# Transposing a unit's rows two units ahead, and a cast put ahead of a tangent, in an attention kernel with routed experts

## The chip, the cores and the metric

The kernel runs on one core of a Trainium2 chip. The metric is the time of one execution in microseconds (us); of several executions the median stands. A profiled execution gives a trace, and its span runs from the first to the last instruction.

## What is computed

One attention layer over 4096 rows of 256 values, whose result is multiplied by a gate that comes from a layer of 8 experts, of which each row uses two:

```python
xn = layernorm(x)                       # x: 1 x 4096 x 256
q, k, v = xn @ Wq.T + bq, xn @ Wk.T + bk, xn @ Wv.T + bv
qk = q @ k.T
theta = 0.5 + 0.2 * sigmoid(qk) + 0.15 * tanh(qk) + 0.1 * relu(qk)
s = softmax(theta) @ v @ Wo.T + bo
gates = softmax(xn @ gate_w.T + gate_b) # 8 experts
top_gates, top_idx = top_k(gates, 2)
selected = take_along(expert_out(xn), top_idx)
g = silu((selected * top_gates).sum())
out = x + s * g
```

## The kernel before

All matrix products are made of three passes of two-part operands (a high part and the remainder, called hi and lo), which is why ScalarE casts a high part and VectorE or GpSimd then makes the remainder wherever an operand is needed.

The program has three stages. The first normalises the rows, makes values, keys and gates, and scatters each row twice into a scratch in HBM, sorted by expert. The second, at issue here, works on two things at once: the first eight chunks of attention scores (a chunk is 4 tiles of 128 keys against a block of 256 queries), and the experts' products, in 39 units of 256 sorted rows. The third runs the attention of all 16 blocks of queries, in steps of one chunk: scores of chunk s, weighting of an earlier chunk.

Each engine has its own instruction stream, written by hand and tied to the others by counting semaphores. In the second stage, step s of `range(EARLY)` (EARLY is 8) makes the scores of chunk s and then the units listed for it: `UNITS = (0, 0, 0, 0, 0, 8, 8, 23)`, so units 0 to 7 follow the scores of chunk 5, units 8 to 15 those of chunk 6, and units 16 to 38 those of chunk 7.

A unit u passes through the engines as follows.

- SyncE loads its 256 rows into one of three buffers `xr` (`load_unit`, L783), released by the transposes of unit u-3.
- TensorE transposes them by four matmuls with the identity into `ps_t[u % 2]` (`transposes`, L804). These wait for the load, and for the remainder of unit u-2 (`t_lo`), which was read out of the same half of `ps_t`.
- ScalarE casts the high part into `xt2_hi[u % 2]` (`split`, L856). It waits for the transposes and for the experts' matmuls of unit u-2 (`y_ready`), which read the same half.
- VectorE makes the remainder `xt2_lo` (`low`, L908).
- TensorE reads the expert's column from `table` into a register (`col`, L846) and runs twelve matmuls (`experts`, L816) into `ps_y[u % 2]`. They wait for the remainder (`t_lo`) and for the eviction of unit u-2 (`y_out`).
- ScalarE copies the result to `y_sb[u % 2]` (`evict`, L861), waiting for the store of unit u-2, and issues the store (`store_unit`, L865).

On TensorE the order within unit u is: the column's register, the transposes of u+1, the experts of u. On ScalarE it is: split of u+1, eviction and store of u-1, and then what a chunk needs. That is the half tangent of the chunk (`tanh_half`, L753) behind the first unit of a step and its full tangent (`tanh_full`, L757) behind the third; in the last step also a copy of the maxima and four exponentials of chunks 0 to 3 (L898). On VectorE the remainder of u+1 stands ahead of the chunk's work: the running maximum, `add_relu` (L770), `theta` (L775), in step 7 the folded maximum (L987, L989) behind the remainder in unit n = 4 of the step, and its reduction (L992) behind that in n = 6. TensorE transposes the folded maximum ahead of unit n = 5 (L834) and the reduced one ahead of n = 7 (L839).

In the third stage ScalarE does in step s: the half tangent of chunk s, which waits for its scores; the casts that `casts(s)` lists, where the high part of a chunk's exponentials goes to `p_hi` (L1196); the full tangent, which waits for `add_relu`. GpSimd makes the remainder `p_lo` of the cast chunk (L1315), and TensorE weights the values with it (L1123 to L1125). Scores of chunk s wait for `theta` of chunk s-2 (`b_done`). The first step of this stage is s = 8 (EARLY): the scores of chunk 8, and the cast of chunk 0, whose exponential is made in the second stage. In step 9 follow the scores of chunk 9 and the first three tiles of the weighting of chunk 0.

Of the kernel before, what the change touches and what calls it, by code (L numbers as in the profile page):

```python
# [35 lines left out]
NU = 2 * S // UR + E - 1  # L36
# [11 lines left out]
NS = NB * CPB  # L48
# [6 lines left out]
EARLY = 8  # L55
# [33 lines left out]
def build(nc, x, wq, wk, wv, wo_t, small, gate_0, expert_rows, expert_0, bo, out):  # L89
# [6 lines left out]
    with ctx:  # L96
# [157 lines left out]
        with nc.Block() as block:  # L254
# [465 lines left out]
            def units(s):  # L720
                return range(UEND[s] - UNITS[s], UEND[s])
# [75 lines left out]
            @block.tensor  # L797
            def _(pe):
                def transposes(u):
                    pe.wait_ge(xr_loaded[u % XBUF], 16 * (u // XBUF + 1))  # L800
                    after(pe, t_lo, u - 1)
                    for t in range(UT):
                        for k in range(KD):
                            tr = nc.tensor.transpose(ps_t[:, u % 2, k, t * P:(t + 1) * P],  # L804
                                                     xr[:, u % XBUF, t, k * P:(k + 1) * P], ident[:])
                    tr.then_inc(t_ready, 1)

                def experts(u, col):
                    pe.wait_ge(t_lo, u + 1)
                    after(pe, y_out, u - 1)  # L810
                    for t in range(UT):
                        n = 0
                        for k in range(KD):
                            hi, lo = (a[:, u % 2, k, t * P:(t + 1) * P] for a in (xt2_hi, xt2_lo))
                            for left, right in passes(hi, lo, *(w[:, k, bass.ds(col, D)] for w in (ew_hi, ew_lo))):
                                mm = nc.tensor.matmul(ps_y[:, u % 2, t, :], left, right, start=n == 0, stop=n == 3 * KD - 1)  # L816
                                n += 1
                    mm.then_inc(y_ready, 1)

                pe.wait_ge(xq_loaded[0], 32)  # L820
                pe.wait_ge(k_lo_done, NG)
                pe.wait_ge(v_lo, NG)
                pe.wait_ge(counted, 1)
                for s in range(EARLY):
                    if s in (3, 4):
                        busy(ps_t[:, 0, 0, 0:P], 8)
                    after(pe, b_done, {2: 0, 3: 1, 4: 2, 5: 3, 6: 4, 7: 6}.get(s, 0))
                    score(s)
                    for n, u in enumerate(units(s)):
                        if s == EARLY - 1 and n == ROWS_N:  # L830
                            pe.wait_ge(folded, 1)
                            pe.wait_ge(b_done, EARLY - 1)
                            for q in range(GT):
                                mm = nc.tensor.transpose(ps_zt[:, q * P:(q + 1) * P], zfold0[:, q * P:(q + 1) * P], ident[:])  # L834
                            mm.then_inc(zt_ready, 1)
                        if s == EARLY - 1 and n == TOP_N:
                            pe.wait_ge(max_done, 1)
                            for q in range(GT):
                                mm = nc.tensor.transpose(ps_top[:, q * P:(q + 1) * P], row_max[:, q].broadcast_to([P, P]), ident[:])  # L839
                            mm.then_inc(top_ready, 1)  # L840
                        if u == 0:
                            pe.wait_ge(table_ready, 1)
                            busy(ps_t[:, 0, 0, 0:P], 12)
                            transposes(0)
                            pe.wait_ge(b_done, UNITS_FROM)
                        col = pe.value_load(table[0:1, 1, u:u + 1], min_val=0, max_val=(E - 1) * D)  # L846
                        if u + 1 < NU:
                            transposes(u + 1)
                        experts(u, col)

            @block.scalar
# [153 lines left out]
            with ExitStack() as ph:  # L1005
# [152 lines left out]
                @block.scalar  # L1158
                def _(act):
                    def weigh_first(j, q):  # L1160
                        i = GT * j + q
                        act.wait_ge(yg_loaded[q], 32 * (j + 1))
                        if not late(i):
                            after(act, g_done, i)
                        nc.scalar.activation(gate_parts(i)[0], yg[:, q, 0], ACT.Identity, scale=weight[:, i, 0:1]).then_inc(y1_done, 1)

                    def shift_rows(j):
                        act.wait_ge(top_ready, j)
                        after(act, d_done, CPB * (j - 2))
                        nc.scalar.copy(top_z[:, (j - 1) % 2, 0, :], ps_m[:, 1, :]).then_inc(top_done, 1)  # L1170

                    def gate_tanh(i):
                        act.wait_ge(mix_done, i + 1)
                        nc.scalar.activation(gate_parts(i)[1], yg[:, i % GT, 1], ACT.Tanh).then_inc(tanh_done, 1)

                    for s in range(EARLY, NS + PV_LAG):
                        j, c = s // CPB, s % CPB
                        if s < NS:
                            after(act, p_lo_done, s - RING + 1)
                            tanh_half(act, s)  # L1180
                        if s < NS:
                            for j2, q in tiles_at(tanh_step, s):
                                gate_tanh(GT * j2 + q)
                        for e in casts(s):
                            er = ring[e % RING]
                            if len(EXP_N) <= e < LAST:
                                act.wait_ge(d_done, e + 1)
                            elif e >= LAST:
                                act.wait_ge(d_last, e - LAST + 1)
                            if e >= len(EXP_N):  # L1190
                                nc.scalar.activation(er[:], er[:], ACT.Exp, scale=0.1).then_inc(exp_done, 1)  # L1191
                            if s == NS + 1:
                                shift_rows(j)
                            act.wait_ge(exp_done, e + 1)
                            after(act, pv_done, e - PBUF + 1)
                            nc.scalar.copy(p_hi[:, e % PBUF], er[:]).then_inc(p_hi_done, 1)  # L1196
                        if s < NS:
                            tanh_full(act, s)
                        if c == 0 and 1 < j < NB:
                            shift_rows(j)  # L1200
                        if s >= NS:
                            for j2, q in tiles_at(tanh_step, s):
                                gate_tanh(GT * j2 + q)
                        for j2, q in tiles_at(scale_step, s):
                            weigh_first(j2, q)
# [155 lines left out]
```

## Time and profile before

| | |
|---|---|
| median of 3 runs | 959.9 us (958.44 to 960.06) |
| the profiled execution | 958.36 us |
| its span | 956.6 us |
| TensorE matmul busy | 917.3 us, 96% |
| GpSimd / VectorE / ScalarE busy | 709.3 us / 672.5 us / 629.5 us |
| units (first to last expert matmul) | 133.07 to 224.40 us |
| scores of chunk 8 begin | 224.69 us |
| scores of chunk 10 begin | 234.54 us |

The page gives each engine's busy time over the whole span. A busy engine is not the limit of every stage, so the waits and the timeline are read by stretch: a row of the timeline gives start, duration, engine, line, operation, and in brackets the idle time of the engine before it and what ended it. TensorE's matmuls overlap: each is recorded with 0.28 us while the next starts 0.12 us later, so distances between starts are what an instruction costs there.

### The profile page before, as it was taken

The page shows a single profiled execution, that of the slowest core. Times are in us where ns is not written, and L with a number is a line of the kernel's source. Part 1 is how long each engine was busy: PE and PEld are TensorE (multiplying, and loading weights), DVE is VectorE, ACT ScalarE, POOL GpSimd, SP SyncE. Part 2 cuts the span into 40 slices and gives each one's busy share as a digit, 9 for nine tenths or more (in the row PEclk, how much of TensorE's full clock was granted, in tenths as well). Part 3 has the DMA queues.
Part 4 walks back from the last instruction along what each step waited for, and adds up shares of the span by engine and source line. Part 5 has one row for each costly group of instructions (what it writes and reads, how often), then busy time and mean ns, then how long its engine had stood idle before and what let it go on. Part 6 is the DMA issues. An engine that isn't in the chain of part 4 may idle for free.

```text
span 956.6 us, 18939 instructions
## 1 busy us (share of the span) xinstructions
PE 917.3 (96%) x7530; PEld 903.9 (94%) x7530; DVE 672.5 (70%) x891; ACT 629.5 (66%) x784; POOL 709.3 (74%) x424
## 2 busy tenths in 40 slices
PE   5898999899999999999999999999999999999988
PEld 5798898888999999999999999999999999999987
DVE  7677875434777777777777767777777676767787
ACT  2664355456676767677767777677767676767675
POOL 2677700071469898989898989898989898989853
PEclk9899999999999999999999999999999999999999
DMA  9776547774011010101010101010101010100101
GB/s 309 270 258 215 178 135 217 204 228 149 12 34 58 10 62 6 62 12 57 16 53 22 50 23 45 23 46 23 45 28 40 28 40 29 39 29 17 34 12 56
DMA packets 53864, 75.95 MB, mean 79 GB/s; under 512 B 6033, under 2 KB 35218, under 8 KB 53394
## 3 DMA queue, kind: packets, MB, share of 16 engines
q1 hardware_dynamic: 41728, 47.72, 16.6%
q0 software_dynamic: 6144, 16.79, 5.6%
q10 hardware_dynamic: 5906, 10.24, 2.9%
q8 instruction: 60, 0.98, 0.4%
q14 instruction: 26, 0.21, 0.1%
HBM read 39.60 MB, written 35.13 MB: 78 GB/s over the span
## 4 chain that ended last, share of the span: by engine, by line
POOL 46%; PE 23%; issue 19%; DVE 5%; ACT 4%; DMA 3%; SPq 0%; POOLq 0%; ACTq 0%; DVEq 0%
POOL p_lo L1315 25%; POOL ring L1307 15%; PE ps_s L747 7%; POOL yg L1299 6%; PE ps_y L816 3%; PE ps_o L1123 2%; PE ps_o L1125 2%; PE ps_o L1124 2%; DMA expert_out_scratch<-y_sb 1%; PE ps_v L458 1%; DMA x_all<-in_x 1%; PE ps_t L804 1%; PE ps_v L445 1%; ACT x_all L211 1%; PE ps_r L471 1%
## 5 line engine op out<-in xcount | busy, mean ns | idle before, releaser
L1315 POOL TENSOR_TENSOR p_lo<-ring,p_hi 128x1024 fp32r<-128x1024 f32 x118 | 283.7, 2404 | 90.9 <-ACT p_hi L1196 90.9
L747 PE MATMUL ps_s<-xq_hi,k_hi 128*128 128x256 f32 x1008 | 285.6, 283 | 1.9 <-issue 1.7
L747 PE MATMUL ps_s<-xq_lo,k_hi 128*128 128x256 f32 x1008 | 284.5, 282 | 0.0
L747 PE MATMUL ps_s<-xq_hi,k_lo 128*128 128x256 f32 x1008 | 284.5, 282 | 0.0
L1123 PE MATMUL ps_o<-vals,p_hi 128*128 128x258 f32 x960 | 273.0, 284 | 5.6 <-POOL p_lo L1315 3.5
L1307 POOL TENSOR_TENSOR ring<-ring,top_z 128x1024 f32<-128x1024 f32 x112 | 271.1, 2420 | 1.0
L1125 PE MATMUL ps_o<-vals,p_lo 128*128 128x258 f32 x960 | 271.0, 282 | 0.0
L1124 PE MATMUL ps_o<-vals,p_hi 128*128 128x256 f32 x960 | 270.7, 282 | 0.0
L775 DVE SCALAR_TENSOR_TENSOR ring<-ps_s,ring 128x1024 f32<-128x1024 f32 x126 | 153.9, 1222 | 117.4 <-ACT ps_s L757 117.4
L753 ACT ACTIVATE ring<-ps_s 128x1024 f32<-128x1024 f32 x126 | 129.5, 1028 | 103.9 <-PE ps_s L747 103.0
L1196 ACT CAST p_hi<-ring 128x1024 fp32r<-128x1024 f32 x128 | 134.5, 1050 | 93.4 <-PE ps_o L1125 89.4
L747 PEld LDWEIGHTS ps_s<-xq_hi,k_hi 128*128 128x128 f32 x1008 | 191.1, 190 | 2.7 <-issue 2.1
L747 PEld LDWEIGHTS ps_s<-xq_lo,k_hi 128*128 128x128 f32 x1008 | 191.0, 189 | 0.0
L747 PEld LDWEIGHTS ps_s<-xq_hi,k_lo 128*128 128x128 f32 x1008 | 190.8, 189 | 0.0
L1123 PEld LDWEIGHTS ps_o<-vals,p_hi 128*128 128x128 f32 x960 | 181.5, 189 | 6.7 <-POOL p_lo L1315 4.3
L766 DVE SCALAR_TENSOR_TENSOR zmax<-ps_s,zmax 128x1024 f32<-128x1024 f32 x110 | 134.7, 1225 | 72.0 <-ACT ring L753 70.9
L1125 PEld LDWEIGHTS ps_o<-vals,p_lo 128*128 128x128 f32 x960 | 181.9, 189 | 0.0
L1124 PEld LDWEIGHTS ps_o<-vals,p_hi 128*128 128x128 f32 x960 | 181.4, 189 | 0.0
L770 DVE SCALAR_TENSOR_TENSOR ring<-ps_s,ring 128x1024 f32<-128x1024 f32 x126 | 153.0, 1214 | 0.0
L757 ACT ACTIVATE ps_s<-ps_s 128x1024 f32<-128x1024 f32 x126 | 127.0, 1008 | 14.1 <-DVE ring L770 13.5
L1191 ACT ACTIVATE ring<-ring 128x1024 f32<-128x1024 f32 x124 | 130.3, 1051 | 2.4 <-DVE ring L1247 1.7
L432 POOL DMA_INDIRECT expert_rows_scratch<-x_all,slot x64 | 64.1, 1002 | 25.8 <-issue 22.2
(224 smaller groups left out, 1181.5 us busy)
## 6 DMA issues: line engine op xcount, KB each, us to landing
xr<-expert_rows_scratch SPq DMA_DIRECT2D x39, 256.0 KB, 3.5
expert_out_scratch<-y_sb ACTq DMA_DIRECT2D x39, 256.0 KB, 3.4
xn_t_scratch<-k_hi SPq DMA_DIRECT2D x16, 256.0 KB, 3.5
xn_t_scratch<-k_lo SPq DMA_DIRECT2D x16, 256.0 KB, 3.9
xq_hi<-xn_t_scratch SPq DMA_DIRECT2D x16, 256.0 KB, 2.6
xq_lo<-xn_t_scratch SPq DMA_DIRECT2D x16, 256.0 KB, 2.9
x_in<-in_x SPq DMA_DIRECT2D x32, 128.0 KB, 2.1
out_y<-x_in SPq DMA_DIRECT2D x32, 128.0 KB, 1.8
```

The costliest lines, as they stand in the source:

```text
L747: mm = nc.tensor.matmul(chunk_ps(s)[:, kt, :], left, right, start=n == 0, stop=n == 3 * KD - 1)
L753: nc.scalar.activation(ring[s % RING][:], chunk_ps(s), ACT.Tanh, scale=0.5).then_inc(th_done, 1)
L766: nc.vector.scalar_tensor_tensor(zmax[:], chunk_ps(s), 0.0, zmax[:], ALU.max, ALU.max).then_inc(c_done, 1)
L770: nc.vector.scalar_tensor_tensor(er[:], chunk_ps(s), 0.0, er[:], ALU.max, ALU.add).then_inc(a_done, 1)
L775: nc.vector.scalar_tensor_tensor(er[:], chunk_ps(s), 1.5, er[:], ALU.mult, ALU.add).then_inc(b_done, 1)
L1123: nc.tensor.matmul(o[:, 0:VW], hi, v[:, 0:VW], start=begin, stop=False, skip_group_check=True)
L1124: nc.tensor.matmul(o[:, 0:D], hi, v[:, VW:VW + D], start=False, stop=False, skip_group_check=True)
L1125: mm = nc.tensor.matmul(o[:, 0:VW], lo, v[:, 0:VW], start=False, stop=end, skip_group_check=True)
L1191: nc.scalar.activation(er[:], er[:], ACT.Exp, scale=0.1).then_inc(exp_done, 1)
L1196: nc.scalar.copy(p_hi[:, e % PBUF], er[:]).then_inc(p_hi_done, 1)
L1307: nc.gpsimd.tensor_tensor(ring[d % RING][:], ring[d % RING][:], top_z[:, d // CPB % 2].broadcast_to([P, KPC, GW]), ALU.subtract).then_inc( ...
L1315: nc.gpsimd.tensor_tensor(p_lo[:, e % PBUF], ring[e % RING][:], p_hi[:, e % PBUF].bitcast(F32), ALU.subtract).then_inc(p_lo_done, 1)
```

## The change

It has two parts. On TensorE the transposes run two units ahead of the experts' matmuls: those of units 0 and 1 stand together at the start, and in unit u those of u+2 take the place of those of u+1, behind a wait for the remainder of unit u. On ScalarE, in step 8 alone, the half tangent of chunk 8 moves from ahead of the cast of chunk 0 to behind it.

```diff
@@ -842,10 +842,12 @@
                             pe.wait_ge(table_ready, 1)
                             busy(ps_t[:, 0, 0, 0:P], 12)
                             transposes(0)
+                            transposes(1)
                             pe.wait_ge(b_done, UNITS_FROM)
                         col = pe.value_load(table[0:1, 1, u:u + 1], min_val=0, max_val=(E - 1) * D)
-                        if u + 1 < NU:
-                            transposes(u + 1)
+                        pe.wait_ge(t_lo, u + 1)
+                        if u + 2 < NU:
+                            transposes(u + 2)
                         experts(u, col)
 
             @block.scalar
@@ -1175,7 +1177,7 @@
 
                     for s in range(EARLY, NS + PV_LAG):
                         j, c = s // CPB, s % CPB
-                        if s < NS:
+                        if EARLY < s < NS:
                             after(act, p_lo_done, s - RING + 1)
                             tanh_half(act, s)
                         if s < NS:
@@ -1194,6 +1196,8 @@
                             act.wait_ge(exp_done, e + 1)
                             after(act, pv_done, e - PBUF + 1)
                             nc.scalar.copy(p_hi[:, e % PBUF], er[:]).then_inc(p_hi_done, 1)
+                        if s == EARLY:
+                            tanh_half(act, s)
                         if s < NS:
                             tanh_full(act, s)
                         if c == 0 and 1 < j < NB:
```

## Rows read from the trace of the kernel before

**Rows 1.** The page, busy time of the engines

```profile
PE 917.3 (96%) x7530; PEld 903.9 (94%) x7530; DVE 672.5 (70%) x891; ACT 629.5 (66%) x784; POOL 709.3 (74%) x424
```

**Rows 2.** Waits of TensorE, 275 us to the end: in total, times, longest us

```profile
PE ps_o L1123 <- POOL p_lo L1315: 1.8, 2, 1.0
```

**Rows 3.** Waits of TensorE, 128 to 262 us, the same columns

```profile
PE ps_y L816 <- DVE xt_lo L908: 3.0, 7, 0.7
...
PE ps_y L816 <- ACT y_sb L861: 1.7, 3, 1.0
```

**Rows 4.** Timeline of TensorE: start, duration, line, operation, idle before

```profile
133.07 0.38 PE L816 MATMUL ps_y<-ew_hi,xt_hi 128*128 x1 [0.30 <-DVE xt_lo L908]
...
136.44 0.60 PE L804 MATMUL ps_t<-ident,xr 128*128 128x128 f32 x4
136.80 0.37 PE L816 MATMUL ps_y<-ew_hi,xt_hi 128*128 x1
...
138.30 0.60 PE L804 MATMUL ps_t<-ident,xr 128*128 128x128 f32 x4
```

**Rows 5.** Timeline of ScalarE, split of unit 3

```profile
137.08 0.59 ACT L856 CAST xt_hi<-ps_t 128x512 fp32r<-128x512 f32 x1 [0.78 <-PE ps_t L804]
```

**Rows 6.** Timeline of VectorE, remainders of units 0 and 3

```profile
132.24 0.69 DVE L908 TENSOR_TENSOR xt_lo<-ps_t,xt_hi 128x512 fp32r<-128x512 f32 x1 [1.01 <-ACT xt_hi L856]
...
137.70 0.69 DVE L908 TENSOR_TENSOR xt_lo<-ps_t,xt_hi 128x512 fp32r<-128x512 f32 x1
```

**Rows 7.** Timeline of ScalarE, behind the scores of chunk 7

```profile
172.83 0.59 ACT L856 CAST xt_hi<-ps_t 128x512 fp32r<-128x512 f32 x1 [3.11 <-PE ps_t L804]
...
174.36 1.03 ACT L753 ACTIVATE ring<-ps_s 128x1024 f32<-128x1024 f32 x1 [0.46 <-ACT y_sb L861]
175.28 0.58 ACT L856 CAST xt_hi<-ps_t 128x512 fp32r<-128x512 f32 x1
```

**Rows 8.** Timeline of VectorE, remainder of unit 18, reduced maximum

```profile
176.56 0.68 DVE L908 TENSOR_TENSOR xt_lo<-ps_t,xt_hi 128x512 fp32r<-128x512 f32 x1
...
188.82 0.41 DVE L992 TENSOR_REDUCE row_max<-ps_s 128x2 f32<-128x256 f32 x1
```

**Rows 9.** Timeline of TensorE: units 10, 19, 18, maxima, third stage

```profile
157.87 0.38 PE L816 MATMUL ps_y<-ew_hi,xt_hi 128*128 x1 [0.51 <-DVE xt_lo L908]
...
176.06 0.63 PE L804 MATMUL ps_t<-ident,xr 128*128 128x128 f32 x4
177.38 0.38 PE L816 MATMUL ps_y<-ew_hi,xt_hi 128*128 x1 [0.69 <-DVE xt_lo L908]
...
183.82 0.44 PE L834 MATMUL ps_s<-ident,zmax 128*128 128x128 f32 x2 [1.05 <-DVE zmax L989]
...
189.29 0.43 PE L839 MATMUL ps_s<-ident,row_max 128*128 128x128 f32 x2 [0.32 <-DVE row_max L992]
...
232.29 0.38 PE L1123 MATMUL ps_o<-vals,p_hi 128*128 128x258 f32 x1 [1.62 <-POOL p_lo L1315]
...
234.54 0.28 PE L747 MATMUL ps_s<-xq_hi,k_hi 128*128 128x256 f32 x1
```

**Rows 10.** The stores' tile y_sb, from issue to landing

```profile
DMA to landing us min/median/max: 2.0/3.4/4.7
```

**Rows 11.** Timeline of ScalarE, last eviction and its store, step 8

```profile
225.45 0.59 ACT L861 COPY y_sb<-ps_y 128x512 f32<-128x512 f32 x1 [1.16 <-DMA expert_out_scratch<-y_sb]
226.06 0.33 ACTq L865 DMA_DIRECT2D expert_out_scratch<-y_sb  x1
227.84 1.03 ACT L753 ACTIVATE ring<-ps_s 128x1024 f32<-128x1024 f32 x1 [1.81 <-PE ps_s L747]
228.76 1.04 ACT L1196 CAST p_hi<-ring 128x1024 fp32r<-128x1024 f32 x1
```

**Rows 12.** Timeline of GpSimd, remainder of chunk 0

```profile
229.88 2.36 POOL L1315 TENSOR_TENSOR p_lo<-ring,p_hi 128x1024 fp32r<-128x1024 f32 x1 [16.45 <-ACT p_hi L1196]
```

**Rows 13.** Timeline of VectorE, last step of chunk 8

```profile
232.33 1.23 DVE L775 SCALAR_TENSOR_TENSOR ring<-ps_s,ring 128x1024 f32<-128x1024 f32 x1 [1.07 <-ACT ps_s L757]
```

## The prediction

> **What bounds the kernel now.** The page comes first: TensorE is busy for 96% of the span [rows 1], so what can be gained is idle time of TensorE, and the question is where it lies. The view of waits, read by stretch, answers that. From 275 us to the end its largest entry is 1.8 us in two waits [rows 2]; there the rest of the kernel follows TensorE, and whatever is gained ahead of it arrives at the end. The stretch of the units (128 to 262 us) holds more: 3.0 us in seven waits for VectorE's remainder of a unit's rows and 1.7 us in three for an eviction [rows 3], beside single ones that I come to. These are idle times against modelled ends of matmuls; the starts in the timeline lose more. So I price by starts.
>
> I write T(u), S(u), R(u), E(u), V(u) for the transposes of unit u (L804), its split on ScalarE (L856), its remainder on VectorE (L908), its twelve expert matmuls (L816) and its eviction (L861). An undisturbed unit takes 1.86 us on TensorE: T(3) starts at 136.44, E(2) at 136.80, T(4) at 138.30, so T takes 0.36 and E 1.50 [rows 4]. Beside it runs the chain of the next unit: S(3) starts at 137.08, 0.64 after T(3) [rows 5], R(3) at 137.70 and lasts 0.69, to 138.39 [rows 6]. E(0) started 0.14 after R(0) ended (132.93 to 133.07) [rows 4, 6]; so E(3) could start at 138.53 and TensorE comes to it at 138.66. The chain has 0.13 us to spare: any work that ScalarE or VectorE does beside it stops TensorE.
>
> **The change, part by part: the clean unit.** T(u+2) now stands where T(u+1) stood, behind a wait for R(u). S(u+1) no longer waits for transposes but for E(u-1), whose operand buffer it overwrites. A matmul is recorded with 0.28 while the twelve of E take 1.50, 0.12 each, so the last one ends 0.16 after E's slot; and a split follows what releases it by 0.04 (T(3) ends at 137.04) [rows 4, 5]. S(u+1) therefore starts 0.20 after E(u-1)'s slot instead of 0.64: 0.44 earlier. TensorE asks for R(u+1) 0.36 earlier than before. The two nearly cancel, and a clean unit stays at 1.86. The wait added ahead of T(u+2) has T and E queued behind it; if R(u) is late, T no longer fills the time. TensorE then goes on with T and 0.36 later with E, so a late R costs about 0.34 more than before, unless R itself comes 0.44 earlier. Instructions and DMAs stay the same in number, and the load of a unit is still released three units ahead of its use, so I cost the extra wait itself at nothing where R is early (the transposes' issue lies under E's 1.50), at 0.1 per late unit otherwise.
>
> **The start.** T(1) leaves the path, T(2) enters it: E(0) waits for R(0) (132.93), then T(2) takes its 0.36. E(0) moves from 133.07 to about 133.4: +0.3.
>
> **The two chunk boundaries inside the units** carry the largest gain. Before, T(17) stands behind the scores of chunk 7 on TensorE, and S(17) behind T(17): it starts at 172.83, after 3.11 us of idle ScalarE [rows 7]. In ScalarE's order V(15) and the chunk's half tangent stand behind S(17); the tangent starts only at 174.36 and pushes S(18) to 175.28, its maximum on VectorE pushes R(18) to 176.56 [rows 7, 8], and E(18) starts at 177.38, 1.32 after T(19) began at 176.06, where 0.36 is clean: 0.96 lost [rows 9]. The same happened with chunk 6 at E(10), which idled 0.51 [rows 9]. T(17) began 0.64 before S(17), at 172.2, which is also where the scores ended. After the change T(17) is transposed ahead of the scores; S(17) and V(15) run while TensorE works on them, and the tangent starts with the scores' end, at 172.2. S(18) then waits for E(16) alone, which ends 0.36 + 1.66 behind 172.2, at 174.2, and R(18) is done 0.62 + 0.69 later, at 175.5, ahead of its need (E(16) at 172.55 and two units of 1.86: 176.3). Gain 0.96 and, by the smaller idle time of the first, about 0.75: 1.7. The later full tangent of the same chunk still stands ahead of one split on ScalarE, and a late R now costs 0.34 more; I give back 0.3 at each boundary: net -1.1.
>
> **The maxima of the first block.** TensorE waits 1.05 at 183.82 for the folded maximum, which VectorE makes behind R(21), and again at 189.29 for the reduction at 188.82, which stands behind R(23) [rows 8, 9]. Both remainders come up to 0.44 earlier once the split doesn't wait for transposes. I take 0.35 and 0.45: -0.8.
>
> **The units behind them** go by the stores. There are two output buffers: an eviction takes 0.59, the store's issue follows, its landing took 2.0 to 4.7, median 3.4 [rows 10, 11], and only then the next eviction into that buffer starts. Between evictions of one buffer lie 3.4 + 0.59 and some 0.1 of starts, 4.1 us, against 2 x 1.86 = 3.72 that TensorE needs. This rate isn't touched. The eviction stands 0.44 earlier against E, which buys a delay of 0.44 once; the last units have one T less on the path (-0.36), and one exponential that makes R late costs 0.34 more: -0.45. If the stores landed slower because the stage is denser, 0.1 us on each would cost half of that for each of the last 15 units, 0.75. First the row: stores land in 2.0 at best and in 3.4 in the middle. The Trainium skill (DMA: Bandwidth & Descriptors, "Queues, rings and completion order") says that each DMA engine takes turns between the queue rows that have work, packet by packet; loads (SyncE's queue) and stores (ScalarE's) would then stretch each other in a denser stage, and the spread of the row agrees. That result is the second rival. By bounds from the row, stores always at 2.0 would take the waits for evictions away, stores at 4.7 would set every pair of units to 5.4.
>
> Units together: +0.3 - 1.1 - 0.8 - 0.45 = -2.05.
>
> **The cast put ahead.** After the last eviction (225.45) ScalarE idles 1.81 until the scores of chunk 8 end, does their half tangent (227.84) and only then the cast of chunk 0 (228.76) [rows 11]; GpSimd's remainder runs from 229.88 for 2.36 [rows 12], and TensorE idles 1.62 until 232.29 [rows 9]. The cast's data are long there. Ahead of the tangent it starts about 1.0 after the eviction (its end and the store's issue), at 226.4, ends at 227.5, still before the scores do, so the tangent is not delayed; GpSimd ends near 229.95 and the weighting starts when the scores of chunk 9 leave TensorE, about 1.8 earlier. But next on TensorE come the scores of chunk 10 (234.54 before), which wait for chunk 8's last VectorE step, 232.33 to 233.56 [rows 9, 13], and that hangs on the tangent, which didn't move. They start at about 233.6: 0.9 of the 1.8 stays. From there TensorE is full, and the 0.9 is carried on. If the last eviction were over 0.4 later against the scores, the cast would push the tangent; that is the cover this edit needs.
>
> **Sum.** -2.05 - 0.9 = -2.95. The profiled execution took 958.36 us (956.6 of span and 1.8 around it), which is 1.5 under the median of the three runs. It would come to 955.4, the median 959.9 to **956.9**.
>
> **Rivals.** One, slower: the wait ahead of the transposes costs more than the early transposes give. Seven waits for the remainder [rows 3] get 0.34 longer, 2.4, with 0.3 at the start, and the boundaries and maxima give nothing since ScalarE, not the transposes, makes R late: +2.7 - 0.9 = +1.8, 961.7. It decides if the half tangent of chunk 7 still starts over 1.5 us behind its scores. For it: the clean unit has no gain of its own. Against it: the 3.11 us in which ScalarE waited for transposes.
> Two, the DMAs take it back: loads and stores land 0.2 to 0.3 later, 1.5 to 2.25 of the units' gain goes, and 0.7 to 1.5 stays: 958.4 to 959.2. For it: the evictions already wait for landings. Against: a stage that is 2% shorter is little denser.
> Three, the transposes don't get ahead, as the loads are late. A load lands 3.4 or so behind its issue and has three units, 5.6 us; only the cast's 0.9 would be left: 959.0. I think it unlikely.
>
> **How the numbers follow.** Forecast 0.62, rival one 0.10, rival two 0.22, rival three 0.06. A measurement of this kernel can tell about 0.2%, 1.9 us, from no change: faster ends at 958.0, slower begins at 961.8. Faster 0.64 (the forecast and the edge of rival two), same 0.27, slower 0.09. The range: at its low end the boundaries give their 1.7 whole and the cast its 1.8, 956.9 - 0.6 - 0.9 = 955.4, and half a microsecond for the spread of the runs, 954.8; at its high end rival two and half of the way to rival one, 959.8.
>
> **What would show it.** Right: the half tangents of chunks 6 and 7 start with their scores' end; E(10) and E(18) don't wait for the remainder; the cast of chunk 0 stands in the 1.81 us gap, and the scores of chunk 10 start right behind VectorE's step for chunk 8. Wrong: waits for the remainder above 3.0 in total with transposes behind them, stores with a median over 3.6, or the tangent of chunk 8 behind the cast.

## The result, and the profile after

The changed kernel takes 953.5 us (952.3 to 955.86), the kernel before beside it 959.9 us (958.44 to 960.06): a ratio of 0.9939, 95% interval 0.9922 to 0.9956. The direction was forecast, the size was not: the time lies 3.4 us under the forecast of 956.9 and 1.3 under the low end of its range. The same pair in a later session gave 0.9951 (0.9936 to 0.9967).

The profiled execution took 952.3 us, of which the span is 950.6 (956.6 before). The page's line of busy times, as [rows 1]:

```profile
PE 915.4 (96%) x7530; PEld 903.6 (95%) x7530; DVE 672.5 (71%) x891; ACT 629.6 (66%) x784; POOL 706.8 (74%) x424
```

TensorE's waits from 275 us to the end, as [rows 2] (in total, times, longest):

```profile
PE ps_o L1125 <- DVE p_lo L1258: 1.4, 1, 1.4
PE ps_s L1125 <- DVE p_lo L1258: 1.0, 1, 1.0
PE ps_o L1125 <- POOL p_lo L1319: 1.0, 1, 1.0
```

And those from 128 to 262 us, as [rows 3]:

```profile
PE ps_t L804 <- DVE xt_lo L910: 5.2, 8, 1.1
PE ps_s L747 <- DVE ring L775: 0.8, 1, 0.8
PE ps_s L834 <- DVE zmax L991: 0.6, 1, 0.6
PE ps_y L816 <- DVE xt_lo L910: 0.4, 1, 0.4
PE ps_t L804 <- issue: 0.3, 1, 0.3
```

One line more of the view of before, beside [rows 3]:

```profile
PE ps_t L804 <- issue: 1.8, 3, 0.8
```

The idle time of TensorE between 128 and 262 us has a new name: the remainder is now waited for by the transposes (5.2 in eight) and hardly by the experts (0.4), and the waits for evictions of [rows 3] are gone. (That holds for this trace; the two other traces of this order, transposes_only and after_again below, keep two such waits each, 0.9 and 0.5 in total.) The sum of waits for the remainder rose, 3.0 to 5.6, and still the stage became shorter. Part of the rise is a change of names: before, the transposes idled 1.8 in three waits put down to "issue", of which 0.3 is left, and all entries of the view together fell from 9.7 to 7.3. Of the 5.2, 0.81 isn't the remainder's at all, as the maxima below show. The third stage is as it was: from the scores of chunk 10 to the end 722.1 before and 722.2 after.

TensorE at the start and in a clean unit (columns as in [rows 4]):

```profile
132.45 0.63 PE L804 MATMUL ps_t<-ident,xr 128*128 128x128 f32 x4 [1.05 <-DVE xt_lo L910]
132.84 0.36 PE L816 MATMUL ps_y<-ew_hi,xt_hi 128*128 x1
...
134.44 0.63 PE L804 MATMUL ps_t<-ident,xr 128*128 128x128 f32 x4
...
136.32 0.60 PE L804 MATMUL ps_t<-ident,xr 128*128 128x128 f32 x4
136.68 0.37 PE L816 MATMUL ps_y<-ew_hi,xt_hi 128*128 x1
```

T(2) stands at 132.45 behind the wait for R(0), E(0) 0.39 behind it. The unit from 134.44 to 136.32 takes 1.88. ScalarE's split of the unit now waits for the experts, as the name behind the arrow tells (compare [rows 5]); VectorE's remainder follows it by 0.03:

```profile
136.58 0.58 ACT L858 CAST xt_hi<-ps_t 128x512 fp32r<-128x512 f32 x1 [0.91 <-PE ps_y L816]
...
137.19 0.69 DVE L910 TENSOR_TENSOR xt_lo<-ps_t,xt_hi 128x512 fp32r<-128x512 f32 x1 [0.17 <-ACT xt_hi L858]
```

Behind the scores of chunk 7, against [rows 7 to 9]: ScalarE, VectorE (remainder of unit 18), and TensorE from the transposes of unit 18 to the experts of unit 18.

```profile
168.56 0.58 ACT L858 CAST xt_hi<-ps_t 128x512 fp32r<-128x512 f32 x1 [0.47 <-ACT y_sb L863]
...
170.83 1.02 ACT L753 ACTIVATE ring<-ps_s 128x1024 f32<-128x1024 f32 x1 [0.69 <-PE ps_s L747]
172.68 0.59 ACT L858 CAST xt_hi<-ps_t 128x512 fp32r<-128x512 f32 x1 [0.83 <-PE ps_y L816]
...
173.30 0.69 DVE L910 TENSOR_TENSOR xt_lo<-ps_t,xt_hi 128x512 fp32r<-128x512 f32 x1 [0.19 <-ACT xt_hi L858]
...
170.57 0.60 PE L804 MATMUL ps_t<-ident,xr 128*128 128x128 f32 x4
...
172.78 0.36 PE L816 MATMUL ps_y<-ew_hi,xt_hi 128*128 x1
...
174.64 0.36 PE L816 MATMUL ps_y<-ew_hi,xt_hi 128*128 x1
```

The tangent (170.83) stands 0.26 behind T(18), which follows the scores at 170.57; before it stood behind a split and an eviction, 2.2 behind the scores. From E(17) to E(18) it takes 1.86, where it took 3.02.

The maxima, against [rows 8, 9]: the folded one is still waited for, 0.65 instead of 1.05; the reduced one (186.18) isn't any longer. Between them the next transposes idle 0.81, and the arrow misleads: the remainder of unit 21, which they wait for, had ended at 179.98 (179.30 + 0.68). What ends late is the load of the column's register (`value_load`), which TensorE's sequencer takes up only behind the folded maximum's transposes: it starts at 181.1, takes 0.81, and two short steps follow until 182.2. Before, the same load took 0.81 there and left 0.82 of idle time, put down to "issue".

```profile
181.09 0.44 PE L834 MATMUL ps_s<-ident,zmax 128*128 128x128 f32 x2 [0.65 <-DVE zmax L991]
182.35 0.63 PE L804 MATMUL ps_t<-ident,xr 128*128 128x128 f32 x4 [0.81 <-DVE xt_lo L910]
...
186.18 0.43 PE L839 MATMUL ps_s<-ident,row_max 128*128 128x128 f32 x2
```

The stores' landing, as in [rows 10]:

```profile
DMA to landing us min/median/max: 2.0/3.5/4.5
```

The end of the units with the cast put ahead, against [rows 11 to 13] and the last lines of [rows 9] (timeline; ScalarE, GpSimd, VectorE, TensorE):

```profile
220.56 0.59 ACT L863 COPY y_sb<-ps_y 128x512 f32<-128x512 f32 x1 [0.45 <-ACT y_sb L863]
221.54 1.05 ACT L1198 CAST p_hi<-ring 128x1024 fp32r<-128x1024 f32 x1 [0.40 <-ACT y_sb L863]
222.58 1.03 ACT L753 ACTIVATE ring<-ps_s 128x1024 f32<-128x1024 f32 x1
...
222.67 2.40 POOL L1319 TENSOR_TENSOR p_lo<-ring,p_hi 128x1024 fp32r<-128x1024 f32 x1 [12.66 <-ACT p_hi L1198]
...
227.07 1.23 DVE L775 SCALAR_TENSOR_TENSOR ring<-ps_s,ring 128x1024 f32<-128x1024 f32 x1 [1.07 <-ACT ps_s L757]
...
225.25 0.28 PE L1125 MATMUL ps_o<-vals,p_hi 128*128 128x258 f32 x1
228.35 0.39 PE L747 MATMUL ps_s<-xq_hi,k_hi 128*128 128x256 f32 x1 [0.79 <-DVE ring L775]
```

The cast starts 0.98 behind the eviction, GpSimd ends in time, the weighting (225.25) follows the scores of chunk 9 without a gap, and the scores of chunk 10 then wait 0.79 for chunk 8's last VectorE step, as the prediction said.

A table of stretches between starts on TensorE tells where the time went. "Old" is the mean of the programs with the old order in that stretch (the kernel before, cast_only, queries_early below), "new" that of transposes_only, after and after_again; where a part alone sets a row, or the clock disturbed one, only the fitting programs are in it.

| stretch | forecast | old | new | difference |
|---|---|---|---|---|
| T(0) to E(0) | +0.3 | 2.09 | 2.48 | +0.39 |
| E(0) to E(8) | 0 | 19.57 | 19.47 | -0.10 |
| E(8) to E(16), chunk 6 | -1.1 with the next | 19.76 | 18.61 | -1.15 |
| E(16) to E(20), chunk 7 | | 8.60 | 7.86 | -0.74 |
| E(20) to E(24), maxima | -0.8 | 11.26 | 10.20 | -1.05 |
| E(24) to E(38) | -0.45 | 29.62 | 29.63 | 0.0 |
| E(38) to scores of chunk 8 | not priced | 1.95 | 1.48 | -0.47 |
| scores of chunk 8 to 10, with the cast | -0.9 | 9.83 | 8.85 | -0.98 |
| sum | -2.95 | | | -4.1 |

The sum, -4.1, lies inside the interval of the second measurement (-3.2 to -6.1 of 957.7) and 0.1 outside that of the first (-4.2 to -7.5 of 959.9). The profiled pair differs by 6.0, since it holds 1.4 more in E(24) to E(38), which is chance (28.9 to 30.4 in the three traces of the new order, 29.1 to 30.4 in those of the old, boundaries_only and one_scatter_wait below included), and 0.6 ahead of T(0) (130.99 to 130.36).

### The profile page after: what moved, and what is told of

Its sections match the earlier page's. It is cut to its first block, busy times and chain, and to the rows that moved or that the text cites. A ratio compares the mean times of both kernels' runs of the same rounds, so it can differ in the third digit from the quotient of the medians.

```text
span 950.6 us, 18939 instructions
## 1 busy us (share of the span) xinstructions
PE 915.4 (96%) x7530; PEld 903.6 (95%) x7530; DVE 672.5 (71%) x891; ACT 629.6 (66%) x784; POOL 706.8 (74%) x424
## 4 chain that ended last, share of the span: by engine, by line
POOL 46%; PE 22%; issue 19%; DVE 5%; DMA 4%; ACT 4%; POOLq 0%; ACTq 0%; SPq 0%; DVEq 0%
POOL p_lo L1319 24%; POOL ring L1311 16%; PE ps_s L747 6%; POOL yg L1303 6%; DMA expert_out_scratch<-y_sb 3%; PE ps_y L816 2%; PE ps_o L1125 2%; PE ps_o L1127 1%; PE ps_o L1126 1%; PE ps_v L458 1%; DMA x_all<-in_x 1%; PE ps_t L804 1%; PE ps_v L445 1%; ACT x_all L211 1%; ACT y_sb L863 1%
```

## The experiments

**The cast alone.** In step 8 only the half tangent moves.

```diff
-                        if s < NS:
+                        if EARLY < s < NS:
                             after(act, p_lo_done, s - RING + 1)
                             tanh_half(act, s)
...
+                        if s == EARLY:
+                            tanh_half(act, s)
```

> Only the cast of chunk 0 goes ahead of the half tangent of chunk 8; the transposes stay as before. Both theories (the prediction, which gave this part 0.9 us, and the reading of the two traces, where the scores of chunk 8 to those of chunk 10 take 8.85 instead of 9.85 us): 0.9 to 1.0 us less than before, and that distance near 8.9 us. A rival, that the two parts need one another since the last eviction comes late without the early transposes: 0 to 0.4 us less, with the tangent pushed behind the cast. This trace is also a second sample of the units as before; if the late split of unit 9 (1.0 us after its transposes began instead of 0.64) was chance, E(8) to E(9) is near 1.9 us here instead of 2.49.

Measured: 956.72 us, ratio 0.9994 (0.998 to 1.0008). From the scores of chunk 8 to those of chunk 10 it takes 8.93 instead of 9.85, and from there to the end 722.2 (722.1 before). The trace shows the 0.9 and that nothing gives it back; the time alone could not tell it from nothing.

**The transposes alone.**

```diff
                             transposes(0)
+                            transposes(1)
...
-                        if u + 1 < NU:
-                            transposes(u + 1)
+                        pe.wait_ge(t_lo, u + 1)
+                        if u + 2 < NU:
+                            transposes(u + 2)
```

> Only the transposes go two units ahead; the tangent and cast stay as before. The prediction's sum: 2.05 us less than before. The reading of the traces: from the first transposes to the scores of chunk 8 4.6 us less (93.7 to 89.1), and 4.5 us less in all. The rival that two executions differed by chance: about 2 us less in the median with a stage of 91 to 92 us.

Measured: 953.98 us, ratio 0.9955 (0.994 to 0.9971). From T(0) to the scores of chunk 8 it takes 90.31 instead of 93.70, -3.4, where the forecast had -2.05. So the error lies in the units, not in the cast.

**The boundaries alone.** The old order, but the transposes of units 9 and 17 stand ahead of the scores of chunks 6 and 7.

```diff
+                AHEAD = (8, 16)
...
-                        if u + 1 < NU:
+                        if u + 1 < NU and u not in AHEAD:
                             transposes(u + 1)
                         experts(u, col)
+                        if u + 1 in AHEAD:
+                            transposes(u + 2)
```

> As before, but the transposes of units 9 and 17 stand ahead of the scores of chunks 6 and 7 (behind the experts of units 7 and 15) instead of behind them. The prediction priced these two places at 1.7 us gained and 0.6 given back, 1.1 us less. If nothing is given back where a late remainder has the transposes as cover again: 1.7 to 2.3 us less, E(9) to E(10) and E(17) to E(18) at 1.86 us. The rival that ScalarE and not the transposes made these remainders late: no change, both distances above 2.4 us.

Measured: 958.2 us, ratio 0.9997 (0.9983 to 1.001): the time shows no gain. The trace does: E(8) to E(16) 18.64 and E(16) to E(20) 7.77, against 19.74 and 8.61. That is -1.94, the whole of what the change gains there, and two transposes moved past the scores are enough for it. The rest of the units lies as before. The interval of the time, -1.6 to +1.0 us, doesn't hold these 1.94. A part of the gap can be TensorE's clock: nine of the twelve executions had a mean granted clock under 0.995, against 16 of 29 of the kernel before. The other three have a median of 955.98, the other thirteen of the kernel before 957.36, which is 1.4 less. This was read afterwards and rests on three executions, so the gap isn't settled. The tangent of chunk 6 and that of chunk 7, ScalarE:

```profile
150.03 0.59 ACT L859 CAST xt_hi<-ps_t 128x512 fp32r<-128x512 f32 x1 [1.41 <-PE ps_t L804]
...
152.58 1.03 ACT L753 ACTIVATE ring<-ps_s 128x1024 f32<-128x1024 f32 x1 [1.20 <-PE ps_s L747]
...
171.28 1.03 ACT L753 ACTIVATE ring<-ps_s 128x1024 f32<-128x1024 f32 x1 [1.01 <-PE ps_s L747]
```

Both wait for the scores and for nothing else.

**The queries' load alone.** One thing the change moves stands in no line of its diff: SyncE loads block 1's queries when the last transposes are done (`sp.wait_ge(t_ready, NU)`), and these now come two units before the end. The experiment keeps the old order and releases this load one unit earlier (the row buffers are turned by one, so that it overwrites none in use).

```diff
-                    sp.wait_ge(t_ready, NU)
+                    sp.wait_ge(t_ready, NU - 1)
```

> As before, but the three buffers of the units' rows are used in another order, so that the queries of block 1, which are loaded over two of them, can be loaded when the transposes of unit 37 are done instead of those of unit 38. The prediction has no term for this: no change. Reading of the traces: the scores of chunk 8 waited for this load (landed at 224.61, scores at 224.69), 0.47 us behind the last expert matmul; they start right behind it, and the time is 0.4 to 0.5 us less. The rival, that the 0.47 us is the start of a new part of the program on TensorE: the distance stays.

Measured: 957.78 us, ratio 0.9992 (0.9976 to 1.0007). E(38) to the scores of chunk 8 takes 1.47 instead of 1.97, as in the changed kernel. The load's two issues on SyncE before, and TensorE from E(38) on; then the issues after the change:

```profile
221.27 0.33 SPq L393 DMA_DIRECT2D xq_hi<-xn_t_scratch  x1
221.65 0.47 SPq L393 DMA_DIRECT2D xq_lo<-xn_t_scratch  x1
...
222.72 0.38 PE L816 MATMUL ps_y<-ew_hi,xt_hi 128*128 x1
224.69 0.36 PE L747 MATMUL ps_s<-xq_hi,k_hi 128*128 128x256 f32 x1 [0.29 <-issue]
```

```profile
214.88 0.33 SPq L393 DMA_DIRECT2D xq_hi<-xn_t_scratch  x1
215.25 0.44 SPq L393 DMA_DIRECT2D xq_lo<-xn_t_scratch  x1
```

Before, the second part was issued at 221.65 and landed 3.0 later, and with that the scores began (224.69). The view put the idle time there down to "issue", 0.3 long, and that is why it was passed over. After, it is issued 4.25 us ahead of the scores (219.50).

**The queries' load held back in the changed kernel**, until the experts of unit 36 have ended, which is where it stood before.

```diff
                     sp.wait_ge(t_ready, NU)
+                    sp.wait_ge(y_ready, NU - 2)
```

> The changed kernel, with the load of block 1's queries held until the experts' matmuls of unit 36 have ended, which is where the transposes of unit 38 released it in the kernel before. Theory A (this load's earlier release is a part of the change's gain that the prediction left out): from the first matmul of unit 38 to the scores of chunk 8 it takes 1.9 to 2.0 us as in the kernel before, where the changed kernel takes 1.47 to 1.51, the loads land some 0.3 behind the last expert matmul's start, and the time is 0.4 to 0.6 over the changed kernel's (about 953.5). Theory B (the distance comes from something else in the last units): 1.5 stays, and the time with it.

Measured: E(38) to the scores of chunk 8 takes 1.91, as the first theory said. The time, 953.77 us and 0.9961 (0.9946 to 0.9977), fits it and can't prove it: the changed kernel's 0.9951 lies in the interval.

**Why E(8) to E(9) took 2.49.** The prediction had seen E(10)'s idle time at chunk 6, but not that the unit ahead of it was 0.63 too long already. Before, S(9) started 0.36 behind the end of its transposes (153.01), and R(9) 0.45 behind the end of the split. ScalarE and VectorE wait for the scatter of the last batch of rows at the start of each of the steps 5, 6 and 7; it is long done (the last scatter is issued at 120.6). Here the waits of steps 6 and 7 are dropped (the same on VectorE).

```diff
-                    act.wait_ge(scattered[batch_of(KPC * s + KPC - 1)], ...)
+                    if s <= UNITS_FROM:
+                        act.wait_ge(scattered[batch_of(KPC * s + KPC - 1)], ...)
```

> The kernel before; ScalarE and VectorE wait for the scatter of the last batch of rows once, in the step of chunk 5, and not again at the start of the steps of chunks 6 and 7, where it is long done. Theory A (these waits, which stand ahead of the first split and the first remainder of a step, are what makes unit 9's split start 0.36 behind its transposes and its remainder 0.45 behind the split): from the experts of unit 8 to those of unit 9 takes 1.86 instead of 2.49, the distance from unit 8 to 16 is 19.2 instead of 19.8, and the time falls by 0.6. Theory B (the late starts are of another source, tied to the place in the program): 2.49 stays, and the time with it.

Split and remainder of unit 9 and E(9) before, then, with the experts of unit 10 instead, without the repeated waits:

```profile
153.37 0.59 ACT L856 CAST xt_hi<-ps_t 128x512 fp32r<-128x512 f32 x1 [4.61 <-PE ps_t L804]
154.41 0.69 DVE L908 TENSOR_TENSOR xt_lo<-ps_t,xt_hi 128x512 fp32r<-128x512 f32 x1 [5.52 <-ACT xt_hi L856]
155.25 0.38 PE L816 MATMUL ps_y<-ew_hi,xt_hi 128*128 x1 [0.39 <-DVE xt_lo L908]
```

```profile
151.62 0.58 ACT L856 CAST xt_hi<-ps_t 128x512 fp32r<-128x512 f32 x1 [3.68 <-PE ps_t L804]
152.24 0.69 DVE L909 TENSOR_TENSOR xt_lo<-ps_t,xt_hi 128x512 fp32r<-128x512 f32 x1 [4.77 <-ACT xt_hi L856]
156.13 0.38 PE L816 MATMUL ps_y<-ew_hi,xt_hi 128*128 x1 [0.78 <-DVE xt_lo L909]
```

The split stands 0.03 behind its transposes (they end at 151.59) and the remainder 0.04 behind the split; E(8) to E(9) takes 1.86. So the first theory was right that the lateness goes with these waits, and wrong on its worth. (That the waits make it isn't shown: the same two waits stand at the start of step 7, and there split and remainder were only 0.08 and 0.09 late before, 0.03 and 0.03 without.) As to the worth, E(9) to E(10) grows to 2.93, the idle time ahead of E(10) to 0.78, and E(8) to E(16) is 19.60, a gain of 0.16 only (956.87 us, 0.9988 with 0.9972 to 1.0003). E(10) hangs on R(10), R(10) stands behind the maximum, and that hangs on the tangent, which still stood behind a split that stood behind transposes. Only with the transposes ahead of the scores does the lateness lie under the scores: after the change R(9) is late by just as much (149.69 + 0.59 to 150.73), and nobody waits for it.

**The new order in the last units alone.** Units up to 24 in the old order, the wait and the early transposes from there on.

```diff
+                LATE = 24
...
+                        if u >= LATE:
+                            pe.wait_ge(t_lo, u + 1)
-                        if u + 1 < NU:
+                        if u + 1 < NU and u <= LATE:
                             transposes(u + 1)
...
+                        if u + 2 < NU and u >= LATE:
+                            transposes(u + 2)
```

> Units 0 to 23 as before; from unit 24 on the transposes stand two units ahead, and the cast stays. Theory that evictions which come 0.44 us earlier take away many store waits: E(23) to E(38) at 30.2 us or less, against 31.0 to 32.2 in three traces with the old order. Theory that the stores' own rate rules this stretch and the rest is chance: 31 to 32 us, as before. Both: the scores of chunk 8 begin 0.5 us earlier behind E(38), as the queries' load is released with the last transposes one unit earlier. In time: 0.5 to 0.7 us less by the second, 1.9 by the first.

Measured: 957.43 us, 1.0001 (0.998 to 1.0023); E(38) to the scores of chunk 8 falls to 1.51, which is the queries' load again; the time shows no gain beside it. In its traced execution TensorE's granted clock fell to 0.50 for some us at 80.1 and again at 189.3, so its stretches are not in the table.

**The changed kernel again**, unchanged, for a second measurement and trace.

> The changed kernel itself, beside the kernel before on another chip than the first time. Segments of the traces so far: transposes -3.3 us (start +0.4; E(8) to E(20) -1.85; E(20) to E(23) -1.1; queries -0.5; the last units, 30.7 to 32.3 us with either order, about -0.2), cast -0.95: 4.3 us less. Theory that the last units gain 1.4 us, as the first pair of traces had it: 5.5 us or more less. The prediction: 2.95 less.

Measured: 952.94 us, 0.9951 (0.9936 to 0.9967), 4.8 less, which is near the 4.3 and doesn't by itself rule out the 5.5. E(24) to E(38) takes 29.65, where the first trace of it had 28.86 and transposes_only 30.39. The forecast's -0.45 for these units has nothing left to stand on.

**A third output buffer, without and with the change.** In both the evictions go round three buffers, so that a store has a unit more to land; a few small tiles change their places to make room.

```diff
-                    after(act, y_stored[u % 2], 16 * (u // 2))
-                    nc.scalar.copy(y_sb[u % 2][:], ps_y[:, u % 2]).then_inc(y_out, 1)
+                    after(act, y_stored[u % YBUF], 16 * (u // YBUF))
+                    nc.scalar.copy(y_sb[u % YBUF][:], ps_y[:, u % 2]).then_inc(y_out, 1)
```

> The kernel before with three output buffers of the units instead of two (room for the third comes from the zeros and from one list of row numbers), so that an eviction waits for the store of three units back. It shows what the stores' landing costs in the old order: TensorE waits 1.7 us for evictions, and ScalarE 6.9 us for landings. If the stores rule the last units, E(23) to E(38) falls from 31 to 32 us to near 29.5 and the time by 2 to 3 us; if ScalarE's queue rules them anyway, by under 1 us.

> The changed kernel with three output buffers. Theory that the early transposes gain by taking store waits away: with no store waits left the two orders come together in the last units, and this is only 2.5 to 3 us under the kernel before with three buffers. Theory that the gain lies at the chunk boundaries, the maxima, the queries and the cast: it stays 4 us under that kernel, near 951 us where the changed kernel is near 953.5.

Measured: without the change 956.34 us, 0.999 (0.9973 to 1.0007); with it 950.56, 0.993 (0.9915 to 0.9946). E(23) to E(38) takes 32.31 and 29.06. In the first, ScalarE's splits still wait 9.7 us for transposes between 195 and 226 us, and TensorE 2.6 us for rows that land late; with the change TensorE's waits there are 0.5 and 0.4, all for the remainder. So the stores did hold the last units of the changed kernel, as the prediction had it. That taking them away pays only together with the early transposes isn't shown: the traced execution of the first, 958.06 us, was slower than its median, and in time both gain, 1.4 (957.72 to 956.34) without the change and 2.4 (952.94 to 950.56) with it. In the executions with a mean granted clock of 0.995 or 0.996 the first gains 2.1 (957.47 in eleven to 955.37 in six). With three buffers the change is worth 5.8 (about 5 in these executions alone), not 2.5 to 3, so taking store waits away isn't what it lives by.

**The maxima one unit later**, in the kernel before and in the changed one with three buffers.

```diff
-            FOLD_N, ROWS_N, MAX_N, TOP_N, SHIFT_N = 4, 5, 6, 7, 8
+            FOLD_N, ROWS_N, MAX_N, TOP_N, SHIFT_N = 4, 6, 7, 8, 9
```

> The kernel before, with the two transposes of the first block's maxima, the exponentials' bias and what hangs on them each one unit later in the step of chunk 7, so that a unit of TensorE's work stands between VectorE's folded maximum and its transposes, and another behind the reduction. Theory A (the idle time at the maxima is a plain wait, and what falls behind it in some executions is TensorE's granted clock): the idle times of 1.05 and 0.32 us ahead of the two transposes go, from the experts of unit 20 to those of unit 24 it takes 1.5 to 2 us less, no stretch at the lower clock stands between 175 and 200 us, and the time falls by 1.5 to 2, to about 956. Theory B (the rate there is set by VectorE, which makes the folded maximum and the remainders): the idle time moves to the remainders of the units behind, and the time stays within 0.5.

> The changed kernel with three output buffers of the experts instead of two, and the maxima's transposes one unit later. Theory A (what is left of idle time at the maxima in the changed kernel is a wait that a unit of work covers): 1 to 1.5 us less than the changed kernel with three buffers (950.6), 949 to 949.6, and 8 to 9 us less than the kernel before. Theory B (the units behind the maxima go by VectorE and ScalarE, with four exponentials that now stand later): within 0.5 of 950.6.

Measured: 957.02 us, 0.9994 (0.9983 to 1.0005), and 949.76 us, 0.9909 (0.9895 to 0.9924). The second is the fastest kernel of this study, 8.3 us under the kernel before beside it and 0.8 under the same kernel without the shift in another session. TensorE's idle times of the first kernel around the maxima:

```profile
183.74 0.38 PE L834 MATMUL ps_s<-ident,zmax 128*128 128x128 f32 x2
188.14 0.43 PE L839 MATMUL ps_s<-ident,row_max 128*128 128x128 f32 x2 [0.31 <-DVE row_max L992]
188.97 0.63 PE L804 MATMUL ps_t<-ident,xr 128*128 128x128 f32 x4 [0.39 <-issue]
```

The 1.05 is gone, the 0.31 is not: the reduction itself stands one unit later with its transposes. E(20) to E(24) is 2.1 shorter in the trace (9.15), but the median fell by only 1.0, and its executions spread over 5.9 us. In the executions with a mean granted clock of 0.995 or 0.996 it fell by 1.4 (957.76 in thirteen to 956.40 in six); where the rest went in the untraced executions isn't known. With the change it is 8.72 against 10.26, and 0.8 of these 1.5 show in the time.

## Why the prediction was wrong in size

**The start** was right (+0.39 for +0.3), and so was the clean unit (-0.1 over eight for 0).

**The boundaries** are the term that was mis-sized: -1.1 was forecast and -1.89 came. The step that failed is "about 0.75" for chunk 6. It was read off one idle time, the 0.51 ahead of E(10) [rows 9], while its reading by starts, which the text itself announces, would have been E(8) to E(10): 5.11 before and 3.72 after, 1.39. The lateness of S(9) and R(9) lay in idle time of ScalarE and VectorE; on TensorE it showed as 0.39 ahead of E(9), one of the seven waits of [rows 3], which the prediction didn't price. At chunk 7 the step was nearer: 0.96 for 1.16 (3.02 to 1.86). What was priced as given back, 0.3 each, came: E(11) to E(12) grew from 1.95 to 2.28, and E(18) to E(20) from 3.73 to 4.14. That it came is luck as far as the dearer late remainder goes, one of its two reasons: boundaries_only has no wait ahead of the transposes and gives back as much (2.25 and 4.13). The other reason, the full tangent ahead of a split, is in both orders.

**The maxima** were a little under-sized (-1.05 for -0.8), and the traces fit the mechanism named, that the fold and the reduction come earlier since the remainders do: E(20) to E(21) fell by 0.40 and E(22) to E(23) by 0.53 (3.26 to 2.73), for 0.35 and 0.45. These two traces had the register load equally long; it took 0.31 in transposes_only, so some 0.1 of the row's 1.05 is chance. No run has this part alone.

**The units behind them** gained nothing, where -0.45 was forecast; the earlier eviction and the one T less bought no time that outlasts the spread of the stores.

**The queries' load** was left out, -0.47. The prediction asked of moved steps that their DMAs count, and looked at the loads of rows; it did not follow `t_ready` to its last reader, which is another load.

**The cast** was right in place, in what is late next, and in size (-0.98 for -0.9). The cover named for it was nearly used up: the last eviction stands 1.06 behind the first scores of chunk 8, 0.30 more than before, where 0.4 was given as the limit, and the tangent starts at 222.58, when the cast lets ScalarE go.

**The rivals.** One (slower) falls with its own test: the tangent of chunk 7 starts 0.26 behind its scores, not over 1.5. Its premise, longer waits for the remainder, holds in the view (5.6 for 3.0; 4.8 without the register load at the maxima). That was also the first sign of being wrong which the prediction named, and it came in a change that was faster: a sum of waits is no price. Two falls: stores land in 3.5 in the middle for 3.4 [rows 10]. The sentence on the Trainium skill's turns among queue rows (DMA: Bandwidth & Descriptors, "Queues, rings and completion order") is neither shown nor contradicted by this; the stage became 5% shorter, and no stretching shows, in the loads' landing either (3.3 in the middle for 3.5). Three falls: no transposes wait for a load in the traces of after and after_again. Single ones do in transposes_only (1.00) and queries_late (1.53), but also in the old order in boundaries_only (1.1).

**The anchor** added to the miss. The sum was put on a median of three runs, 959.9; beside the experiments the same kernel had medians of 957.86, 957.72 and 958.03, and its profiled execution 958.36. Mis-sized terms make 1.2 us of the 3.4; the rest lies in the spread between executions and sessions, and it isn't settled further.

## What to carry to other kernels

When an order is changed by hand, list every reader of each semaphore whose time moves, loads on other queues included: the largest thing left out here was a load in another engine's stream. Price a stall by the distance between starts from the last clean unit to the next clean one, not by the idle times that the view of waits names. And where two engines wait for one another's small pieces at a boundary, put the piece that needs nothing new ahead of the long one: two transposes ahead of two chunks of scores gave 1.9 of the 4.1 us that the traces show of this change, though alone they didn't show in the time.

## What the runs showed of the hardware

**TensorE's clock fell to its lower level (1.2 GHz) behind short idle times, in some executions.** In the first stage every trace has some us at a granted clock of 0.50 between 24 and 32 us. Behind 36 us only three of the fourteen fell again, queries_early, queries_late and last_units_only; their mean granted clocks are 0.994, 0.991 and 0.987, and none of the nine traces with 0.995 or 0.996 did. In queries_early TensorE idled 1.04 us ahead of the folded maximum's transposes and 1.04 ahead of the next unit's, whose register load took 1.03 (timeline):

```profile
183.42 0.44 PE L834 MATMUL ps_s<-ident,zmax 128*128 128x128 f32 x2 [1.04 <-DVE zmax L989]
184.90 1.09 PE L804 MATMUL ps_t<-ident,xr 128*128 128x128 f32 x4 [1.04 <-issue]
```

Its windows ahead of that and behind it (length, busy time of PE, PEld, DVE, ACT and POOL, then the granted clock, DMA share, GB/s):

```profile
178.00:183.00 5.00, 4.38 (x38) 4.17 (x36) 3.76 (x6) 3.26 (x5) 0.00 (x0) 1.00 0.89 224
184.90:187.00 2.10, 2.10 (x10) 2.10 (x11) 0.36 (x1) 0.98 (x2) 0.00 (x0) 0.50 0.30 116
```

The granted clock was 1.00 up to 183 us and 0.50 from 184.9 on; the four transposes took 1.09 instead of 0.63. E(20) to E(24) took 13.02 where the kernel before took 11.33: 1.7 more, of which 0.2 is the longer register load and the rest the fall. It occurs in the new order too: in queries_late it came behind 1.53 us of idle time for a late load, at 204.6 (timeline, then the window).

```profile
202.63 0.63 PE L804 MATMUL ps_t<-ident,xr 128*128 128x128 f32 x4 [1.53 <-DMA xr<-expert_rows_scratch]
```

```profile
204.60:206.50 1.90, 1.90 (x11) 1.90 (x10) 0.65 (x2) 1.03 (x3) 1.90 (x2) 0.51 0.81 284
```

The kernel before idled 1.05 and 0.82 ahead of the same transposes [rows 9] and kept its clock in the traced execution, so idle times of this size don't always bring it about. What decides was not found.

**A register load on TensorE took 0.3 to 1.1 us, and showed where TensorE had stalled ahead of it.** The column's loads of the kernel before, in ns (min, median, max; after the change 297/523/1100):

```profile
L846 PEldq TENSOR_LOAD <-table x39: 295/403/913, 131.3 to 221.2; - x39
```

In a clean unit a load leaves no idle time on TensorE, as the units follow one another at 1.86; behind the folded maximum it left 0.82.

**A late start went with a repeated wait for something long done.** With the wait the split and the remainder of unit 9 started 0.36 and 0.45 late, without it 0.03 and 0.04. For unit 17, behind the same waits one step later, it was 0.08 and 0.09 with and 0.03 without, so the waits alone don't make the 0.4. Whether the place of the instructions behind them does was not separated.
